# Other steps for the group products of a two-level fast-weight recurrence, with the keys joined ahead of it

**Profiler page.** How to read it: one execution, slowest core, us unless ns; L and a number is a source line. 1 busy time by engine, 2 the same in 40 slices (tenths; PEclk the granted TensorE clock), 3 DMA queues, 4 the chain that set the end, 5 groups by cost and what they waited for, 6 DMA issues and landing times. The chain is left out here.

```text
span 2602.2 us, 37174 instructions
## 1 busy us (share of the span) xinstructions
PE 1890.5 (73%) x13746; PEld 1159.0 (45%) x13746; DVE 2281.7 (88%) x4671; ACT 896.1 (34%) x1920; POOL 385.0 (15%) x261
## 2 busy tenths in 40 slices
PE   6864567868686868868686868678686868686765
PEld 4631453626253443626263544536272634445351
DVE  3749879999998999999999989999998999999981
ACT  2531223333333434333333434243333434342212
POOL 0000003020211203030202102030302112030303
PEclk8955688979796989979797969889796979798877
DMA  3000002020211102020201111020202111120202
GB/s 79 1 1 17 5 13 68 16 66 22 56 31 26 47 23 61 18 66 22 66 22 48 32 31 49 16 69 19 66 22 58 30 34 40 32 54 17 70 1 74
DMA packets 101029, 96.70 MB, mean 37 GB/s; under 512 B 38894, under 2 KB 67855, under 8 KB 100625
## 3 DMA queue, kind: packets, MB, share of 16 engines
q1 hardware_dynamic: 100850, 94.33, 14.3%
HBM read 80.64 MB, written 13.63 MB: 36 GB/s over the span
## 5 line engine op out<-in xcount | busy, mean ns | idle before, releaser
L515 POOL TENSOR_TENSOR gx<-xT,gb 128x512 f32<-128x512 f32 x256 | 384.3, 1504 | 2197.9 <-DMA gb<-g_rows 1546.2
L1294 PE MATMUL h_ps<-prod,ident 128*128 128x128 f32 x2304 | 322.1, 300 | 166.8 <-DVE prod L929 166.8
L1339 PE MATMUL l_pair<-gx,w 64*128 64x512 f32 x1024 | 320.9, 702 | 96.2 <-POOL gx L515 54.1
L1294 PEld LDWEIGHTS h_ps<-prod,ident 128*128 128x128 f32 x2304 | 297.6, 210 | 193.8 <-DVE prod L929 191.1
L1572 ACT ACTIVATE hT<-l_pair 128x1024 f32<-128x1024 f32 x256 | 263.5, 1029 | 293.5 <-PE l_pair L1339 293.5
L1294 PE MATMUL h_ps<-zprod,ident 128*128 128x128 f32 x2304 | 293.5, 282 | 6.3 <-DVE zprod L890 5.0
L1294 PEld LDWEIGHTS h_ps<-zprod,ident 128*128 128x128 f32 x2304 | 269.3, 193 | 57.6 <-issue 24.0
L1353 PE MATMUL y_ps<-hT,w 128*64 128x512 f32 x1024 | 291.2, 648 | 0.1
L910 DVE TENSOR_TENSOR prod<-rk,eh 128x384 f32<-128x384 f32 (+6 forms) x224 | 252.6, 1169 | 27.0 <-ACT eh L1621 27.0
L1199 PE MATMUL ring_ps<-oT,slowT 64*128 64x512 f32 x256 | 121.5, 1036 | 137.2 <-ACT kqT L1514 114.8
L1167 PE MATMUL ring_ps<-slowT,oT 64*128 64x256 f32 (+1 forms) x768 | 185.5, 456 | 36.8 <-ACT v L1491 21.9
(11 more groups left out here) (205 smaller groups left out, 2759.2 us busy)
## 6 DMA issues: line engine op xcount, KB each, us to landing
gb<-g_rows SPq DMA_DIRECT2D x256, 256.0 KB, 4.0
raw<-gram_rows SPq DMA_DIRECT2D x128, 64.0 KB, 2.3
gram_rows<-exT SPq DMA_DIRECT2D x496, 16.0 KB, 1.8
out_h<-h_all SPq DMA_DIRECT2D x16, 256.0 KB, 2.8
kqT<-in_dft SPq DMA_DIRECT2D x1, 1536.0 KB
w<-in_L_ffn_w SPq DMA_DIRECT2D x3, 512.0 KB
g_rows<-gT SPq DMA_DIRECT2D x16, 64.0 KB, 1.5
prod<-in_phase SPq DMA_DIRECT2D x1, 864.0 KB
```

The lines of the kernel that those rows point to most:

```text
L515: pool.tensor_tensor(gx[e % 2][:], xT[:], gb[slot][:, e % CHUNK, :], ALU.mult).then_inc(gx_ready, 1)
L1294: mm = T_.matmul(h_ps[half][:, 0:HH * DH], ident[:], src[:, half * HH:(half + 1) * HH, j, :], start=(j == 0 and not last), stop=(j == m - ...
L1339: mm = T_.matmul(l1_ps[a], w1[rows, e, :], gx[e % 2][rows, :], start=True, stop=True)
```

**Old kernel.**

| what | value |
|---|---|
| median of 3 runs | 2596.57 us (2589.34 to 2609.08) |
| profiled execution: its time / span | 2604.24 us / 2602.2 us |
| VectorE (DVE) busy | 2281.7 us (88%) |
| TensorE (PE) busy | 1890.5 us (73%) |
| ScalarE (ACT) busy | 896.1 us (34%) |
| GpSimd (POOL) busy | 385.0 us (15%) |
| VectorE idle in front of `hmax` for the sums of h (PE) | 20.3 us in 36 waits, longest 2.1 us |
| VectorE idle in front of `prod` for the exponentials (ACT) | 27.0 us in 97 waits, longest 1.8 us |
| ScalarE waiting for stores of the unit before | 156.6 us in 35 waits, longest 6.0 us |
| granted TensorE clock over the span | 0.835 of full speed |

**Reference program.**

```python
q = sum_norm(elu_p1(q)); k = sum_norm(elu_p1(k)); rk = softmax(rk)
def ff_step(W, inp):                       # first level
    qt, kt, vt, bt = inp
    v_old = einsum('bhij,bhj->bhi', W, kt)
    W = W + (bt * (vt - v_old))[..., :, None] * kt[..., None, :]
    return W, einsum('bhij,bhj->bhi', W, qt)          # z
def rec_step(carry, inp):                  # second level, its query is the last h
    R, h = carry
    zt, kt, vt, bt = inp
    q_rec = softmax(h)
    v_old = einsum('bhij,bhj->bhi', R, kt)
    R = R + (bt * (vt - v_old))[..., :, None] * kt[..., None, :]
    h = zt + einsum('bhij,bhj->bhi', R, q_rec)
    return (R, h), h
# then out = hs @ out_W, a residual, LayerNorm, 16 experts with top 2, a residual
```

**Change tried.**

`BESIDE` is reordered: the four units of `gram` stand at the second, fourth, sixth and seventh of the eight steps instead of the third to the sixth; the values fill the rest in the same order, with `rv` 2 and 3 at the fifth step. In VectorE's stream whatever is left of `elu` of the next tile (`keys`) is run ahead of the recurrence, so nothing of it is left for the weaving inside.

```diff
 BESIDE = [[("v", 0), ("v", 1), ("rv", 0)],
-          [("v", 2), ("v", 3), ("rv", 1)],
-          [("gram", 0), ("v", 4)],
-          [("gram", 1), ("v", 5)],
+          [("gram", 0), ("v", 2)],
+          [("v", 3), ("rv", 1)],
+          [("gram", 1), ("v", 4)],
+          [("v", 5), ("rv", 2), ("rv", 3)],
           [("gram", 2), ("v", 6)],
           [("gram", 3), ("v", 7)],
-          [("rv", 2), ("rv", 3)],
           []]
...
                 run(chain(init(t), () if first else r_dot(t), r_delta(t)))
+                run(keys)
                 halves = rec(t, 0), rec(t, 1)
```

**Effect.** The edit cost 1.9% of the run time.

The changed kernel takes 2647.36 us (median of 4 runs, 2642.15 to 2652.74) against 2595.33 us of the kernel before beside it: ratio 1.0193, 95% interval [1.0145, 1.0241]. It is 52 us slower, above the forecast range of 2584 to 2624 us.

What follows compares the result with a forecast made beforehand. VectorE was taken to bound the recurrence. Per tile, about 2.1 us lost against 1.0 and 0.6 us gained gave net +0.5 us, times 15 tiles +7 us: 2602 us, range 2584 to 2624 us.

Steps and rivals of the forecast that it cites:

- 1.0 us comes back in the third step and 0.6 in the fourth: Third step, freed of a unit, gains about 1.0 us per tile; the fourth gains 0.6 us.
- at most some 30 us in all: Inside the recurrence, VectorE's idle time is all the change can return: at most some 30 us, near 20 in reach.
- the moved key work starts the recurrence 3.5 us later: Start of a recurrence: key work moves out of gaps to ahead of it, 3.5 us later start; first piece returns 1.1 us.
- h of the second step comes no earlier for it: Second step: the first unit fills the 1.19 us TensorE idles before the sums that make h, so h is no earlier.
- 2.1 us per tile are lost: Start of a recurrence and second step: VectorE idles instead of working, about 2.1 us per tile lost.
- the 0.5 us net: Per tile: loss of about 2.1 us against gains of about 1.0 and 0.6 us, net +0.5 us, times 15 tiles +7 us.
- the strongest way to a slower kernel: Last unit, one step later: if transfers slip by 3 us, each next tile waits some 2 us, about 2635 us.

**Why the prediction was wrong.**

The change put the group-product units of the next tile at the second, fourth, sixth and seventh step of the eight-step recurrence instead of the third to the sixth, and joined all keys on VectorE ahead of it. The forecast was 2602 us; measured are 2647.36 us against 2595.33.

**The main cause.** VectorE's work is the same (2280.0 us busy against 2281.7); it waits for TensorE's sums inside the recurrence, 82.8 us in all against 24.8. TensorE is late in three steps, in part by its order of work and in part by its clock.

- Second step, 3.4 us per tile longer. A unit now stands in this short step, VectorE comes to it without key work in between, and TensorE is slow: it idles 2.17 and 2.02 us around the first sums of the recurrence, and the first step has a mean clock of 0.75 of 2.4 GHz instead of 1.00.
- Fifth step, 1.6 us longer. No unit stands ahead of its second sums any more; TensorE idles 2.21 us there instead of 1.15, and the same sums take 4.13 us instead of 2.50, at a clock partly of 1.2 GHz. With 8 unread matmuls in that idle time the step was as before, 9.84 us.
- Sixth step, 1.2 us longer. Two pairs of values went behind the fifth step's sums and push the sixth step's back. With the pairs ahead of the sums the step was as before, 10.06 us.

Against this the third and fourth step gain 1.6 us, the stretch between two recurrences 0.85 and the stretch up to the second step 0.3. The net 3.4 us times 15 tiles is 51 of the 52 us. The loss needs both halves of the change: the keys moved alone gave 2607.37 us and the steps changed alone 2590.01 us, beside 2596.78 us of the kernel before. With both, and the two pairs moved ahead of the fifth step's sums, the kernel takes 2591.71 us.

**The forecast that 1.0 us comes back in the third step and 0.6 in the fourth, and at most some 30 us in all.** The two sizes are right: 1.0 and 0.6 us per tile were measured. The bound looked at VectorE's waits inside the recurrence alone. Outside it the stretch between two recurrences became shorter too, by 2.1 us per tile with the steps changed alone. A part of that is the clock: in the kernel before, the last step's second sums took 5.18 us or more in 14 of 16 tiles, and 3 of its 11 middle tiles had 45.0 us or more in this stretch, at a mean clock of 0.59 or less. With the steps changed alone these sums take 3.84 us in 14 of 16 tiles, and no middle tile has more than 41.3 us. With unread matmuls at the start of a recurrence, the tiles with slow last sums have 42.3 us, the others 41.1 to 41.5.

**The forecast that the moved key work starts the recurrence 3.5 us later, that h of the second step comes no earlier for it, and that 2.1 us per tile are lost.** The direction is right: VectorE idles in the second step. The sizes are not. The key work takes 4.96 us ahead of the recurrence, and the time from a tile's first key products to h of the second step is 2.8 us longer (44.9 against 42.1 us, means of 11 tiles); up to the end of the second step 3.1 us are lost. The forecast took TensorE's chain behind the first step's sums with the durations of before, and these did not hold: an expert's first matmuls took 2.08 us instead of 1.13. With matmuls that nobody reads in the two idle stretches the clock there is 1.00, the second step falls from 8.64 to 7.48 us, and the kernel takes 2604.24 us.

**The step that failed: nothing was set down for the fifth and sixth step.** The sum treated the steps that lose a unit as pure gain and looked at the new place of the first unit alone. In the fifth step the unit, about 1 us of matmuls in the gap ahead of the sums, was replaced by two pairs behind them. This costs 2.8 us per tile. With 1.0 us more for the start than forecast, and 0.85 us gained between two recurrences where the sum had nothing, the 0.5 us net became 3.4.

**The forecast that the strongest way to a slower kernel is the last unit's transfers, late for the next tile.** It did not happen: the reciprocals of the group products wait no more than 0.1 us in any tile of the trace. The kernel became slower by more than that way would have made it, by another.

**The two halves of the change do not add.** The keys alone cost 11 us, the steps alone give 7 us, both together cost 52; the sum of the forecast took them as independent. The fifth and sixth step are 2.8 us per tile longer with the steps alone as well, and are paid for there by the third and fourth and by the shorter stretch between two recurrences. What the key move adds to these steps is the second step: a unit in it costs nothing as long as the keys are woven in (5.32 us against 5.23), but 8.64 us come out when VectorE runs ahead of TensorE and TensorE's clock is low; without the unit it is 7.08. The other part is the stretch between two recurrences, 41.1 us with the steps alone and 42.4 with both, 43.3 before: with both, every third or fourth tile has 45.0 us, at a mean clock of 0.59, and with the steps alone none has.

**What stays open.** The length of an idle stretch does not settle whether the clock falls behind it. Filling the fifth step's idle with 8 unread matmuls brought that step back to 9.84 us and changed nothing in the whole (2650.16 us): now the last step's sums, behind the same 2.61 us of idle, took 5.47 us instead of 3.84. And filling the idle at the start kept the clock up in the fifth step of most tiles, behind an unchanged 2.21 us. Which of the stretches gets the slow clock was not isolated. So the parts of the clock and of the order in the 52 us can be told step by step, but not as two sums.

**What to carry to other kernels.**

Filler work for an engine that waits belongs ahead of the operation that the others wait for, inside its idle time; the same work right behind it delays the next step. It has to fit there: in the short second step, with TensorE already late, the step took 8.64 us with a unit in it and 7.08 without. When work is moved, look at every step that it leaves as well as at those that it enters, and ask of TensorE how long it will idle there: with 1.1 us more idle in front of them, the sums of one step took 4.13 us instead of 2.50. A local fix of a slow clock has to be judged by the whole time, because the slow stretch may only move. And two changes that each look harmless have to be measured together: here they gave +11 and -7 us alone and +52 together.

**What the runs showed of the hardware.**

- TensorE's clock fell behind idle stretches of 2.0 to 2.6 us, in some places and not in others: the last step's second sums took 5.47 us or 3.84 us behind the same 2.61 us. The Trainium skill, "TensorE: Matmul & The Clock Gate", "Part 1: The HAM clock gate", says that the gate sets the clock "based on how busy the PE has been recently", at 1.2 or 2.4 GHz; the trace agrees with both levels (0.50 of the full clock from 1322.50 to 1325.70 us of the changed kernel, 1.00 in the first step of the kernel before).
- Matmuls that nobody reads made the changed kernel faster, 2647.36 to 2604.24 us, when they filled the idle at the start of a recurrence: the granted clock there went from 0.75 to 1.00.
- The last product of the keys (128x256) took 1.53 us ahead of the recurrence against 0.59 us inside it. In the changed kernel GpSimd ran its expert products beside the key work, and was slowed itself, 4.50 us for two against 1.27 us for one:

```profile
1311.79 1.27 POOL L515 TENSOR_TENSOR gx<-xT,gb 128x512 f32<-128x512 f32 x1 [0.94 <-PE l_pair L1340]
1314.15 4.50 POOL L515 TENSOR_TENSOR gx<-xT,gb 128x512 f32<-128x512 f32 x2 [1.08 <-PE l_pair L1340]
```

  The Trainium skill, "SBUF — State Buffer", "SBUF: two separate sides", has VectorE operations with two SBUF inputs and GpSimd operations that read SBUF exclude each other for a whole instruction; these two durations agree with it. No run isolated it.
